# Order of the first loads, projections and transposes in the prologue of a differential-attention kernel

### Which function is being tuned?

```python
h = layernorm(x)
q = rope(h @ Wq) * scaling          # 16 heads, each with two maps of 32 features
k = rope(h @ Wk)
v = h @ Wv                          # 64 features a head
probs = softmax(q @ k.T)            # 32 maps
w = probs[:, :, 0] - lam * probs[:, :, 1]
attn = w @ v
x = x + (rms_norm(attn) * subln_g * (1 - LAMBDA_INIT)) @ Wo
x = x + ffn(layernorm(x))           # two experts with a gate
```

### Which lines change?

The two weights wq and wv are issued later by GpSimd: wq when tile 2 of x has landed, and wv when wq has. The constants other than the bf16 identity are issued behind tile 9. For tiles 4 and 8 TensorE does the key projections ahead of the tile's transposes, ScalarE copies the tile before to hT ahead of normalising, and VectorE takes the products of its steps 5 to 8 ahead of the statistics. The small lambda computation stands later.

```diff
+EARLY = (4, 8)
...
         for t in range(1, 4):
             load_tile(t)
-        for dst, src in ((identf, identf_d), (ones32, ones32_d),
-                         (blk8, blk8_d), (gvec, gvec_d)):
-            sp.dma_start(out=dst[:, :], in_=src[:, :]).then_inc(s_cst, 16)
-        sp.dma_start(out=lamv[:, :], in_=lamv_d[0:1, :].partition_broadcast(128)).then_inc(s_cst, 16)
         for t in range(4, NT):
             load_tile(t)
+            if t == 9:
+                for dst, src in ((identf, identf_d), (ones32, ones32_d),
+                                 (blk8, blk8_d), (gvec, gvec_d)):
+                    sp.dma_start(out=dst[:, :], in_=src[:, :]).then_inc(s_cst, 16)
+                sp.dma_start(out=lamv[:, :], in_=lamv_d[0:1, :].partition_broadcast(128)
+                             ).then_inc(s_cst, 16)
...
         for t in range(NT + 4):
-            if t < NT:
-                te.wait_ge(s_h, t + 1)
-                ...
+            if t < NT and t not in EARLY:
+                turn_tile(t)
             c, part = t // 4 - 1, t % 4
...
                 project(("k", 0, c, 0), 0, NCH)
                 project(("k", 0, c, 1), 0, NCH)
+                if t in EARLY:
+                    turn_tile(t)
...
-        for t in range(NT + 5):
+        def ahead(t):
             if t + 1 < NT:
                 shift(t + 1)
             if t + 3 < NT:
                 stats(t + 3)
-            if t == 3:
+
+        for t in range(NT + 5):
+            if not 5 <= t <= 8:
+                ahead(t)
+            if t == 12:
                 lambda_products()
-            if t == 6:
+            if t == 15:
                 lambda_weight()
...
                 keep_values(("v", 0, 2 * c + part - 2))
+            if 5 <= t <= 8:
+                ahead(t)
...
         for t in range(NT):
+            if t in EARLY:
+                keep_turned(t - 1)
             normalize(t)
-            if t >= 1:
+            if t >= 1 and t not in EARLY:
                 keep_turned(t - 1)
             if t + 2 < NT:
                 rstd(t + 2)
-            if t == 5:
+            if t == 14:
                 lambda_exps()
...
-        for kind in "kqv":
-            load_weight(kind, 0)
+        load_weight("k", 0)
         for b in range(3):
+            if b == 2:
+                gp.wait_ge(s_xld[2], 16)
+                load_weight("q", 0)
             gp.memset(Kb[b][:, :], 1.0)
             for m in range(2):
                 i = gp.memset(Qb[b][m][:, :], 0.0)
         i.then_inc(s_kz, 1)
+        gp.wait_ge(s_wq, 16)
+        load_weight("v", 0)
```

More of the change, by code:

```diff
@@ L654, in norms, with turn_tile @@
             mm.then_inc(s_pu, 1)
-        for t in range(NT + 4):
-            if t < NT:
-                te.wait_ge(s_h, t + 1)
[L659 to L664, removed]
+        def turn_tile(t):
+            te.wait_ge(s_h, t + 1)
+            if t >= 2:
+                te.wait_ge(s_ht, t - 1)
+            for c in range(NCH):
+                mm = te.transpose(trb[t % 2][:, c * 128:(c + 1) * 128],
+                                  hb[t % 2][:, c * 128:(c + 1) * 128], identb[:, :])
+            mm.then_inc(s_tr, 1)
+        for t in range(NT + 4):
+            if t < NT and t not in EARLY:
+                turn_tile(t)
             c, part = t // 4 - 1, t % 4
```

### Where does the old version spend its time?

How to read it: one execution, slowest core, us unless ns; L and a number is a source line. 1 busy time by engine, 2 the same in 40 slices (tenths; PEclk the granted TensorE clock), 3 DMA queues, 4 the chain that set the end, 5 groups by cost and what they waited for, 6 DMA issues and landing times.

```text
span 2230.5 us, 64401 instructions; the slowest of 8 cores (2214.1 to 2230.5 us)
## 1 busy us (share of the span) xinstructions
PE 1990.6 (89%) x23498; PEld 819.8 (37%) x23728; DVE 874.7 (39%) x1847; ACT 2067.5 (93%) x2342; POOL 452.5 (20%) x510
## 2 busy tenths in 40 slices
PE   4868999999999999999888889998899898998977
PEld 2542333443334433344333333433234333342334
DVE  5742344333443344443222224334343323433345
ACT  4538999999999999999999999999999999999964
POOL 5862443114541144431100000100000000000000
PEclk9877999999999999999999999999999999999998
DMA  9533112011112121222562132112411113211021
GB/s 248 169 93 50 42 38 49 23 47 47 45 33 44 34 52 28 63 63 63 97 122 44 44 100 44 24 34 63 119 38 39 44 32 119 45 44 44 3 94 38
DMA packets 59401, 137.46 MB, mean 62 GB/s; under 512 B 13008, under 2 KB 33776, under 8 KB 52960
## 3 DMA queue, kind: packets, MB, share of 16 engines
q1 hardware_dynamic: 32160, 88.30, 16.1%
q0 software_dynamic: 26944, 45.04, 8.6%
HBM read 112.41 MB, written 33.46 MB: 65 GB/s over the span
## 4 chain that ended last, share of the span: by engine, by line
ACT 50%; PE 31%; issue 11%; POOL 3%; DVE 3%; DMA 2%; ACTq 1%; SPq 0%; DVEq 0%; POOLq 0%
ACT pt L1304 48%; PE psS L697 10%; PE psX L713 6%; PE psZ L730 4%; PE psP L639 3%; PE psP L631 1%; PE psP L743 1%; PE psP L768 1%; PE psP L780 1%; DMA xb<-x 1%; ACT zb L1283 1%; DMA wk_s<-wk 1%; PE pn L780 1%; POOL Est L1383 1%; POOL Ost L1384 0%
## 5 line engine op out<-in xcount | busy, mean ns | idle before, releaser
L1304 ACT ACTIVATE pt<-psS 128x1024 bf16<-128x1024 f32 x2048 | 1922.3, 1034 | 39.7 <-PE psS L697 31.8
L697 PE MATMUL psS<-Qb,Kb 64*64 64x512 bf16 x8192 | 842.6, 398 | 133.9 <-ACT pt L1304 105.7
L713 PE MATMUL psX<-pt,Vb 64*64 64x512 bf16 x4096 | 603.8, 381 | 0.3 <-ACT pt L1304 0.2
L713 PE MATMUL psY<-pt,Vb 64*64 64x512 bf16 x4096 | 597.2, 381 | 0.2 <-issue 0.2
L697 PEld LDWEIGHTS psS<-Qb,Kb 64*64 64x64 bf16 x8192 | 267.5, 104 | 841.3 <-issue 820.2
L730 PE MATMUL psZ<-pt,ones_s 128*32 128x512 bf16 x4096 | 319.3, 389 | 0.5 <-ACT pt L1304 0.5
L713 PEld LDWEIGHTS psX<-pt,Vb 64*64 64x64 bf16 x4096 | 246.0, 106 | 95.1 <-issue 10.1
L713 PEld LDWEIGHTS psY<-pt,Vb 64*64 64x64 bf16 x4096 | 224.1, 106 | 0.6 <-issue 0.6
L1427 POOL DMA_DIRECT2D attn_s<-anbuf x31 | 17.3, 559 | 758.2 <-DVE anbuf L1031 693.2
L1383 POOL TENSOR_TENSOR Est<-tec,tos 128x512 bf16<-128x512 f32 x48 | 62.9, 1311 | 325.2 <-DVE toc L910 324.1
L639 PE MATMUL psP<-hT,wk_s 128*128 128x512 bf16 x355 | 110.2, 408 | 16.8 <-issue 10.7
(11 more groups left out here) (200 smaller groups left out, 1701.6 us busy)
## 6 DMA issues: line engine op xcount, KB each, us to landing
Kb<-K_s SPq DMA_DIRECT2D x192, 128.0 KB, 4.2
Vb<-V_s SPq DMA_DIRECT2D x24, 1024.0 KB, 6.1
xb<-x SPq DMA_DIRECT2D x32, 512.0 KB, 5.3
V_s<-vst POOLq DMA_DIRECT2D x64, 128.0 KB, 2.3
x<-x SPq DMA_DIRECT2D x16, 512.0 KB, 8.0
out<-zb POOLq DMA_DIRECT2D x12, 512.0 KB, 11.1
K_s<-Est POOLq DMA_DIRECT2D x32, 128.0 KB, 2.2
K_s<-Ost POOLq DMA_DIRECT2D x32, 128.0 KB, 2.2
```

The source lines that it names most:

```text
L697: mm = te.matmul(psS[kh * 64:kh * 64 + 64, p * 1024 + hd * 512:p * 1024 + hd * 512 + 512], Kb[ks % 3][r:r + 64, k0:k0 + 64], Qb[u % 3][m][ ...
L713: mm = te.matmul(bank[hd * 64:hd * 64 + 64, :], Vb[vs % 2][r:r + 64, j * 128 + hd * 64:j * 128 + hd * 64 + 64], pt[r:r + 64, p0 + hd * 512 ...
L1304: sc.activation(pt[:, r * 1024:r * 1024 + 1024], psS[:, p * 1024:p * 1024 + 1024], AF.Exp, scale=SCALE).then_inc(s_se, 1)
```

### What were the times without the change?

| what | before |
|---|---|
| time, median of 3 runs | 2223.82 us (2222.15 to 2331.7) |
| the profiled execution: time; span of its slowest core | 2232.03 us; 2230.5 us |
| ScalarE busy, share of the span | 2067.5 us, 93% |
| TensorE (matmul) busy | 1990.6 us, 89% |
| VectorE busy | 874.7 us, 39% |
| GpSimd busy | 452.5 us, 20% |
| DMA share in the stretches 10:20, 20:30, 30:40, 40:50 us | 1.01, 1.12, 1.07, 1.01 |
| GpSimd busy in the stretches 60:70, 70:80, 80:90 us | 8.49, 8.64, 8.89 us |
| first exponential of the main loop | shortly behind 170 us |

### What did the forecast say?

The main loop, bound by ScalarE, should only begin earlier; the change acts in the prologue, through GpSimd's start. Savings of 4 + 2 - 1 = 5 us, or 0.2%, gave 2218 us, range 2209 to 2226 us.

### Faster or slower?

Run time stayed within half a per cent, up by 0.31%.

The changed kernel took 2230.55 us (median of 7 runs) against 2223.82 us of the kernel before in the same runs. The ratio is 1.0031, with a 95% interval of 1.0019 to 1.0043: it is about 7 us slower, a small loss, but clear of the noise.

A forecast was written before the change was run, and what follows sets the result against it.

The forecast's parts named there:

- carry an earlier start on to the end of the prologue: Prologue: GpSimd goes on almost without idle time after its first rotation at 40.76 us, carrying its start to about 108 us.
- minus 1 us for the values' weight: GpSimd's value stores in the prologue: needing wv there takes back perhaps 1 us of the gain.
- the queue served them one after another anyway: Weight loads: wq and wv, issued 0.9 us apart, landed about 13 us apart, so issuing them later gives x little.
- as before: Landing of wv in the prologue: still at 46 to 48 us despite its later issue, with TensorE still waiting for it.
- which GpSimd reaches only after two rotations: GpSimd's value stores: wv is needed for these, behind two rotations, so it takes back perhaps 1 us.
- The 4 us of the new order: Fourth tile's copy to hT: with copy and key projection put first, it comes at about 28 us, not 32.03; 4 us saved.
- the 2 us of the small loads: Fifth tile of x in the prologue: fewer small packets ahead of it may save 1 to 2 us more.
- The prediction's own other side: Slower if wq lands late: wv lands 4 us later, transposes and values pile up on TensorE, 2228 us.

### Why was the prediction wrong?

The prediction was 2218 us in a range of 2209 to 2226 us, a gain of 5 us; measured were 2230.55 us, a loss of about 7 us. The sum was 4 us for a first key projection that no longer stands behind the normalising of the fifth tile of x, 2 us for small loads out of the fifth tile's way, minus 1 us for the values' weight. It was reckoned at GpSimd, whose rotations (its combining of each projection's products with cosine and sine) were thought to carry an earlier start on to the end of the prologue. Stretches and times below are medians over the eight cores where no core is named.

- **The main cause, mis-sized and put on the wrong path: the values' weight (wv).** The prediction had it landing at 46 to 48 us as before, with about 1 us given back. GpSimd now issues wv only when the queries' weight (wq) has landed, at 33.1 us; it landed at 50.8 us on the slowest core, and the first value projection started 4.8 us later than before (median of eight cores, 50.3 against 45.5 us). With the three weights issued at the start again and all else as changed, the loss was gone (ratio to before 0.9998); with this later issue alone on the kernel before, the whole loss was there (1.0033). The step that failed was "the queue served them one after another anyway", and from it "as before". That the queue serves them in order is right, and it is just what makes the wait harmful: a queue that already holds the next load goes on to it, and an issue that waits for the landing adds its delay and then the full 17.7 us (slowest core) of a transfer in a full DMA stretch. With wv issued directly behind wq, both still held back, wv landed 11.3 us behind wq instead of 16.0, the projection started at 44.8 us and the ratio was 1.0013 (0.9994 to 1.0031). The 4.8 us are a net: with the later issue of the weights alone the projection started 8.9 us later than before, and the rest of the change gave 4.1 us of that back; which part of it did stays open.

The Trainium skill, DMA: Bandwidth & Descriptors, section Queues, rings and completion order, says that each DMA engine takes turns between the queues that have work for it. The trace of the kernel before agrees: wq and wv, issued 0.9 us apart from GpSimd's queue, landed about 13 us apart while x went on landing from SyncE's. On the order within a queue the section speaks of SyncE's and ScalarE's queues alone; that GpSimd's queue served wq first is this trace's own finding. The same page of the Trainium skill, section Anatomy of one DMA — SWDGE (gpsimd) path, says that a DMA's wait on a semaphore is made by the issuing engine before anything is handed over. Here too the trace agrees: GpSimd stood 15.7 us for wq before it issued wv.

- **What the values' weight holds up was taken too narrowly.** The prediction counted it against GpSimd's value stores, "which GpSimd reaches only after two rotations". But TensorE works in order: the transposes of the next tiles and the second key chunk stand behind the first value projection, and GpSimd's third rotation needs that chunk. The third rotation came 11.3 to 12.3 us behind the start of the first value projection on every core before. That path had next to no slack even before: on six of the eight cores GpSimd waited 0.2 to 3.0 us for it. It hid, because the core whose rows the prediction used is one of the two on which GpSimd went on without a gap. GpSimd was held at the other end too: in the changed kernel its first rotation started 0.9 us behind the issue of wv on every core, at 35.3 us, though its input had been ready for 1.2 to 4.0 us; with the weights issued at the start it started at 33.3 us.

- **The 4 us of the new order and the 2 us of the small loads: near as a sum, shared out wrongly, and worth nothing while wv is waited for.** With the weights at the start again and the rest as changed, the fourth tile's copy came 3.9 us behind the start of its normalising instead of 6.7, so the order gave 2.7 us rather than 4. The normalising itself came 3.0 us earlier (20.2 against 23.1 us), where 1 to 2 were forecast for the small loads: it stands behind the fifth tile's statistics, and that tile landed earlier. Of the 6 us forecast, 5.4 were there at the fourth tile's copy, and GpSimd's first rotation started 4.4 us earlier than before (33.3 against 37.7 us), but its third no earlier (58.1 against 57.3 us). With the wait for wv taken away in the changed kernel (the value projections took another weight, the traffic stayed), the third rotation started at 54.3 us and the ratio was 0.9980 (0.9966 to 0.9995). So the lead is real, and it goes into the wait for wv. That the 3.0 us are the small loads' is read from the trace; they were not moved alone.

- **A term that was missed: VectorE's new order.** The change puts VectorE's look-ahead (a tile's statistics, about 1.9 us) behind the step instead of ahead of it at steps 5 to 8, and ahead again from step 9. This leaves three blocks of statistics between the first values and the second key products instead of two. From the first value projection to the third rotation the changed kernel took 13.7 us, the kernel before 11.6 us. With VectorE's order at steps 7 and 8 put back alone it took 11.9 us. M_s, the row of shifts whose store ends the prologue, was stored at 159.3 us instead of 161.4. In time these 2 us could not be confirmed: that kernel's ratio was 1.0034 (1.0015 to 1.0053), against 1.0031 of the changed kernel.

- **The rest of the prologue only passed the delay on.** From the third rotation to the store of the row of shifts it took 97.3 us before and 97.5 us after. The hole in the loads of x (DMA share 0.13 in 50 to 60 us) did not lengthen it, so the loads had slack there. The sum of the three stretches is 4.8 + 2.1 + 0.2 = 7.1 us, against 7.2 us at the end of the prologue and 6.7 us in the time.

- **The prediction's own other side was the right story.** It said that wv would be issued only after wq and land 4 us later, with transposes and values piled up behind it, for 2228 us. Its 4 us were 4.8, and with the 2.1 us of VectorE's order, which it lacks, the time was 2230.55 us. It was made to hang on a late wq, but the wait was there on every core: wq took 20.5 to 23.6 us from its issue on the eight cores, in the full DMA stretch.

### What carries over to other kernels?

To hold a load back behind another, place it later in the queue rather than let the issuing engine wait for the first to land: the wait adds the latency of a busy stretch (here wv landed 16.0 us behind wq instead of 11.3), and blocks that engine's own work too. Before crediting an earlier start, follow the in-order program of every engine to the next place where it must wait for something that the change does not bring forward. And when look-ahead work is moved behind a step for some iterations, count what stands ahead of the first step at which it moves back.

### What did the runs show of the hardware?

- On the slowest core after, TensorE's granted clock was 0.50 in 40 to 50 us, where it had no matmul (its last ended at 36.8 us), and 0.70 in the next 10 us: the lower level, 1.2 GHz, and then a mix of it and the upper, 2.4 GHz. The first value projection took 3.57 us for 16 matmuls, and 16 matmuls of the same shape took 1.91 us from 65.55 us on, with a granted clock of 1.00. This is in line with the Trainium skill, TensorE: Matmul & The Clock Gate, Part 1, which says that an idle TensorE falls back to half its clock. It explains little of the loss: with a wait of only 4.0 us the same projection took 3.44 us on a core of the kernel before.
- With the DMA share near 1 (0.97 to 1.12 in the stretches of 10 us from 10 to 50 us on the slowest cores before and after), a queries' or values' weight that GpSimd issued alone took 16.9 to 23.1 us to land on the slowest cores of the runs (10.9 to 25.5 us over all their cores); of two that it issued back to back, the second landed 11 to 14 us behind the first on the slowest cores (8 to 16 us over all; in the kernel with wv directly behind wq at 32.8 and 43.7 us, 12.18 + 20.6 and 13.09 + 30.6 us).
